# New orders for the first blocks and the last phases of a gated recurrence with a quantised FFN, with the last two tiles' h turned on TensorE

## The diff under test

The first phases of VectorE, ScalarE and GpSimd get orders of their own, as do the last two on every engine: the loop ends at phase 30 and the rest is written out, call by call, so the phases past the end, in which most calls were empty, are gone. The additions of bo to the residuals of tiles 0 and 1 move from the front of GpSimd's order to behind the steps of phase 0, and w_down is loaded ahead of bo. The weight sums are all on ScalarE; a clamp in f32 before the cast becomes a Relu in the cast and a trim of the bf16 weights behind it. Three steps of tiles 0 to 2 have their low parts on VectorE. The h of tiles 30 and 31 is turned by TensorE rather than by a DMA, that of tile 31 in halves, whose rounding and copying are split between ScalarE and VectorE. There are fewer filling matmuls (`keep_up`) at the start. The function `keep_up` had been called in the down products and behind two products of tile 0 too.

```diff
-SUM_AT = {(0, 0): 0, (0, 1): 2, (0, 2): 3, (0, 4): 4, (0, 6): 5}
-SUM_ON_VECTOR_AT = {(0, 0): 1}
-TOTAL_AT = {(0, 1): 0, (0, 4): 1, (0, 7): 2}
-CAST_AT = {(1, 0): 0, (1, 1): 1, (1, 2): 2, (1, 6): 3, (2, 1): 4, (2, 6): 5}
+SUM_AT = {(0, 0): 0, (0, 1): 1, (0, 2): 2, (0, 4): 3, (1, 1): 4, (1, 6): 5}
+TOTAL_AT = {(0, 2): 0, (0, 5): 1, (1, 7): 2}
+CAST_AT = {(0, 6): 0, (1, 0): 1, (1, 2): 2, (1, 4): 3, (2, 1): 4, (2, 2): 5}
 WEIGHTS_AT = {
-    (0, 2): (("mean", 0), ("inverse", 0)), (0, 3): (("round", 0),), (0, 4): (("clamp", 0),),
-    (0, 5): (("mean", 1), ("round", 1)), (0, 6): (("clamp", 1), ("inverse", 1)), (0, 7): (("round", 2),),
-    (1, 0): (("clamp", 2),), (1, 1): (("round", 3),), (1, 3): (("mean", 2),), (1, 5): (("clamp", 3), ("inverse", 2)),
-    (1, 6): (("round", 4),), (1, 7): (("clamp", 4),), (2, 0): (("round", 5),), (2, 2): (("clamp", 5),),
+    (0, 3): (("round", 0),), (0, 5): (("round", 1),), (0, 7): (("trim", 0),),
+    (1, 0): (("trim", 1),), (1, 1): (("round", 2),), (1, 3): (("round", 3), ("trim", 2)), (1, 5): (("trim", 3),),
+    (2, 1): (("round", 4),), (2, 3): (("round", 5),), (2, 5): (("trim", 4),), (2, 7): (("trim", 5),),
 }
-FIRST_PHASE, END_PHASE = -3, TILES + 5
+MEAN_BEFORE = {(0, 3): 0, (0, 7): 1, (2, 1): 2}
+KEPT_ON_VECTOR = {(0, 5), (1, 1), (2, 1)}
+FIRST_PHASE, LAST_PHASES = -3, 30
+END_TILE = TILES - 1
...
+        h_t = [b[:, :].bitcast(F16)[:, 0:HALF].rearrange("p (j n) -> p j n", j=JB // 2) for b in u_bank]
+        h_t_before = z_bank[0][:, :].bitcast(F16)[:, 0:INNER].rearrange("p (j n) -> p j n", j=JB)
...
+            if not steps_taken(tile, s) or (ops is nc.gpsimd and (tile, s) in KEPT_ON_VECTOR):
...
+                if not active(tile) or tile >= END_TILE - 1:
...
+            sp.dma_start(w_f32[2][:, :], w_down).then_inc(ffn_w[2], 16)
             sp.dma_start(bo_sb[:, :], bo.to_broadcast([P, DIM])).then_inc(bo_loaded, 16)
             load_residual(0)
             load_residual(1)
-            sp.dma_start(w_f32[2][:, :], w_down).then_inc(ffn_w[2], 16)
...
                 kept_full(pool, nc.gpsimd, p - 1, 6)
                 kept_low(pool, nc.gpsimd, p - 1, 6)
-                add_bias(p + 1)
+                if p > 0:
+                    add_bias(p + 1)
...
+                if p == 0:
+                    add_bias(0)
+                    add_bias(1)
...
+            def h_rounded_for_turn(tile):
+                after(act, h_scale_done, tile)
+                after(act, hq_done, tile - 1)
+                nc.scalar.activation(h_round[:, :], h[:, :], ACT.Copy, bias=MAGIC_16,
+                                     scale=h_scale[:, 0:1]).then_inc(h_round_done, 1)
+            def turned_before_last():
+                act.wait_ge(turned_for_last, 1)
+                after(act, down_done, END_TILE - 3)
+                nc.scalar.activation(hq_t[(END_TILE - 1) % 2][:, :, :], h_t_before, ACT.Copy,
+                                     bias=-F16_MAGIC).then_inc(before_last_done, 1)
+            def round_first_half(tile):
+                after(act, h_scale_done, tile)
+                act.wait_ge(turned_for_last, 1)
+                nc.scalar.activation(h_round[:, 0:HALF], h[:, 0:HALF], ACT.Copy, bias=MAGIC_16,
+                                     scale=h_scale[:, 0:1]).then_inc(h_half_round[0], 1)
+            def turned_first_half(tile):
+                act.wait_ge(h_half_turned[0], JB // 2)
+                after(act, down_done, tile - 2)
+                nc.scalar.activation(hq_t[tile % 2][:, 0:JB // 2, :], h_t[0], ACT.Copy,
+                                     bias=-F16_MAGIC).then_inc(hq_half_done[0], 1)
...
             def cast_weights(piece):
-                act.wait_ge(w_clamped, piece + 1)
-                nc.scalar.activation(w_half(w_q, piece // 2, piece % 2), w_half(w_f32, piece // 2, piece % 2), ACT.Copy,
-                                     bias=-MAGIC).then_inc(w_ready, 1)
+                act.wait_ge(w_rounded, piece + 1)
+                act.wait_ge(pool_const, 1)
+                nc.scalar.activation(w_half(w_q, piece // 2, piece % 2), w_half(w_f32, piece // 2, piece % 2), ACT.Relu,
+                                     bias=past_least[:, 0:1]).then_inc(w_raised, 1)
             def prepare(tile, s):
-                if (tile, s) == (-1, 3):
+                if (tile, s) == (-1, 6):
...
+            square(0)
+            halve_bias()
...
-                square(p + 2)
+                if p not in (-2, -1, 0):
+                    square(p + 2)
                 input(p + 1)
+                if p == -1:
+                    square(1)
                 if p != 0:
                     new_state(p, 0)
                 prepare(p, 0)
+                if p == 0:
+                    square(2)
                 silu_half(p - 2, 0)
                 new_state(p, 1)
...
+            h_rounded(26)
+            new_state(29, 2)
+            gate_tanh(30)
+            new_state(29, 3)
+            gate_in_units(30)
...
+            silu_half(30, 0)
+            h_rounded(29)
+            h_integers(29)
+            y_integers(31)
+            silu_half(31, 0)
+            silu_half(31, 1)
+            h_rounded_for_turn(30)
+            turned_before_last()
+            round_first_half(31)
...
-                if what == "clamp":
-                    dve.wait_ge(w_rounded, n + 1)
-                    nc.vector.tensor_scalar(w, w, MAGIC - 1.0, MAGIC + 1.0, ALU.max, ALU.min).then_inc(w_clamped, 1)
+                if what == "trim":
+                    w = w_half(w_q, m, n % 2)
+                    dve.wait_ge(w_raised, n + 1)
+                    nc.vector.tensor_scalar(w, w, 2.0, 1.0, ALU.min, ALU.subtract).then_inc(w_ready, 1)
...
+            def up_half(tile, n):
+                after(dve, u_done[n], tile)
+                after(dve, silu_done[n], tile)
+                after(dve, h_round_done, tile - 1)
+                half = slice(n * HALF, (n + 1) * HALF)
+                nc.vector.tensor_tensor(h[:, half], silu[:, half], u_bank[n][:, :],
+                                        ALU.mult).then_inc(up_done[2 * n + 1], 1)
+            def max_half(tile, n):
+                after(dve, up_done[2 * n + 1], tile)
+                after(dve, h_top_done, tile - 1)
+                nc.vector.tensor_reduce(h_max[:, n:n + 1], h[:, n * HALF:(n + 1) * HALF], AX.X, ALU.max,
+                                        apply_absolute_value=True).then_inc(h_max_done[2 * n + 1], 1)
+            def h_largest_of_halves(tile):
+                for n in range(2):
+                    after(dve, h_max_done[2 * n + 1], tile)
+                nc.vector.tensor_reduce(h_top[:, :], h_max[:, 0:2], AX.X, ALU.max).then_inc(h_top_done, 1)
+            def round_second_half(tile):
+                after(dve, h_scale_done, tile)
+                dve.wait_ge(turned_for_last, 1)
+                nc.vector.tensor_scalar(h_round[:, HALF:INNER], h[:, HALF:INNER], h_scale[:, :], MAGIC_16, ALU.mult,
+                                        ALU.add).then_inc(h_half_round[1], 1)
+            def turned_second_half(tile):
+                dve.wait_ge(h_half_turned[1], JB // 2)
+                after(dve, down_done, tile - 2)
+                nc.vector.tensor_scalar(hq_t[tile % 2][:, JB // 2:JB, :], h_t[1], -F16_MAGIC, None,
+                                        ALU.add).then_inc(hq_half_done[1], 1)
             def output(tile):
                 if not active(tile):
...
+            norm_stats(0, 1)
+            norm_mean(0, 1)
+            carry_over(0)
+            scan(0)
+            retained(0)
+            find_units()
+            norm_stats(1, 1)
+            norm_mean(1, 1)
+            carry_over(1)
+            make_units()
+            scan(1)
+            candidate(0)
+            retained(1)
+            clamp_z(0)
+            split_a()
+            norm_stats(2, 1)
+            norm_mean(2, 1)
+            carry_over(2)
+            kept_high(0, 1)
+            scan(2)
+            for p in range(0, LAST_PHASES):
+                if p > 0:
...
+            max_quarter(29, 1)
+            output(27)
+            h_largest(29)
+            h_clipped(29)
+            h_inverse(29)
+            h_scaling(29)
+            residual(31)
+            norm_stats(31, 2)
+            norm_mean(31, 2)
+            up_half(30, 1)
+            normed(31)
+            y_largest(31)
+            y_stepsize(31)
+            y_scaling(31)
+            y_rounded(dve, 31)
+            output(28)
+            up_half(30, 0)
+            max_half(30, 1)
+            gate_up_step(31)
+            max_half(30, 0)
+            h_largest_of_halves(30)
+            down_step(29)
+            h_clipped(30)
+            h_inverse(30)
+            h_scaling(30)
+            up_half(31, 0)
+            max_half(31, 0)
+            output(29)
+            down_step(30)
+            up_half(31, 1)
+            max_half(31, 1)
+            h_largest_of_halves(31)
+            h_clipped(31)
+            h_inverse(31)
```

(218 more changed lines are left out.)

243 lines of the change are left out of this document (192 added, 51 removed).

## The computation

```python
# attention part: 16 sequences, 256 steps, DIM 256, 16 heads of 16
def step(carry, xs):
    r, state = carry
    qt, kt, vt = xs                    # q = layernorm(x), k = v = ctx
    r = decay * r + kt * vt
    retained = (qt * r).reshape(B, D)
    inp = retained @ Wi.T + bi
    gate = jax.nn.sigmoid(inp @ Wg.T + bg)
    blended = gate * state + (1.0 - gate) * inp
    state = jnp.tanh(blended @ A.T + inp @ Bm.T)
    out = state @ Wo.T + bo
    return ((r, state), out)
x = x + scan(step)
# FFN on layernorm(x), INNER 1024: bitlinear quantises weights to -1, 0, 1 over their mean, and rows to 8 bits
gate = jax.nn.silu(_bitlinear(y, w_gate))
up = _bitlinear(y, w_up)
x = x + _bitlinear(gate * up, w_down)
```

## Where the time went without the edit

| What | us |
| --- | --- |
| time, median of 3 runs (405.14 to 405.92) | 405.31 |
| time of the profiled execution | 405.41 |
| span of the profiled execution | 403.3 |
| PE busy (92% of the span) | 370.6 |
| DVE busy (85%) | 343.7 |
| ACT busy (64%) | 259.8 |
| POOL busy (52%) | 209.3 |

### Its profile

One profiled execution on the slowest core, in us unless ns is written; L12 is line 12 of the kernel. 1 busy time (PEld: TensorE's weight loads), 2 busy tenths in 40 slices (PEclk: granted clock), 3 DMA queues, 4 the chain that ended last, 5 costly groups with the idle time before them and its releaser, 6 DMA issues.

```text
span 403.3 us, 16598 instructions
## 1 busy us (share of the span) xinstructions
PE 370.6 (92%) x5841; PEld 329.8 (82%) x5931; DVE 343.7 (85%) x1317; ACT 259.8 (64%) x692; POOL 209.3 (52%) x681
## 2 busy tenths in 40 slices
PE   5699899999999999999999999999999999998842
PEld 2588789899898999998998999999999998996421
DVE  4368798899998999999999999999999999988681
ACT  2276566677667666676677677666676677665532
POOL 2327666555566555565555656555655555544200
PEclk9889999999999999999999999999999999999685
DMA  7901012334342242333333323223434332211312
GB/s 264 388 14 42 2 42 67 67 83 80 80 68 69 69 53 69 80 82 80 80 83 80 80 66 71 64 60 67 82 80 80 82 54 54 30 43 26 65 43 65
DMA packets 54034, 30.83 MB, mean 76 GB/s; under 512 B 36416, under 2 KB 52928, under 8 KB 53568
## 3 DMA queue, kind: packets, MB, share of 16 engines
q1 hardware_dynamic: 53088, 28.46, 29.5%
q10 hardware_dynamic: 864, 1.31, 1.0%
HBM read 17.17 MB, written 4.19 MB: 53 GB/s over the span
## 4 chain that ended last, share of the span: by engine, by line
PE 77%; issue 5%; DVE 5%; POOL 4%; ACT 4%; DMA 3%; SPq 1%; another core or an unknown queue 1%; POOLq 0%; DVEq 0%
PE z_bank L890 26%; PE z_bank L942 13%; PE front L920 7%; PE down_bank L1038 7%; PE z_bank L976 6%; PE front L935 6%; PE u_bank L1022 5%; PE g_bank L1022 3%; DMA bo_sb<-bo 2%; POOL kept_lo L234 2%; PE front L987 1%; POOL kept L226 1%; ACT state L378 1%; PE g_bank L1000 1%; ACT silu L453 1%
## 5 line engine op out<-in xcount | busy, mean ns | idle before, releaser
L226 POOL TENSOR_TENSOR kept<-state,scaled_gate 128x32 f32<-128x32 f32 x223 | 59.1, 265 | 119.9 <-ACT state L378 118.7
L378 ACT ACTIVATE state<-z_bank 128x32 f32<-128x32 f32 x256 | 50.5, 197 | 94.5 <-PE z_bank L890 90.2
L890 PEld LDWEIGHTS z_bank<-kept_hi,a_part 128*128 128x128 f16 x2040 | 83.1, 96 | 22.2 <-DVE kept_hi L641 9.0
L890 PE MATMUL z_bank<-kept_lo,a_part 128*128 128x16 f16 x2040 | 90.6, 170 | 2.4 <-POOL kept_lo L234 1.7
L890 PE MATMUL z_bank<-kept_hi,a_part 128*128 128x16 f16 x2040 | 89.3, 170 | 3.6 <-DVE kept_hi L641 1.8
L890 PEld LDWEIGHTS z_bank<-kept_lo,a_part 128*128 128x128 f16 x2040 | 68.6, 96 | 9.4 <-POOL kept_lo L234 3.2
L234 POOL TENSOR_TENSOR kept_lo<-kept,kept_hi 128x32 f16<-128x32 f32 x223 | 57.8, 259 | 27.9 <-DVE kept_hi L641 14.6
L641 DVE TENSOR_TENSOR kept_hi<-state,scaled_gate 128x32 f16<-128x32 f32 x255 | 49.3, 193 | 19.4 <-ACT state L378 15.6
L1038 PE MATMUL down_bank<-w_q,hq_t 128*128 128x256 bf16 x256 | 57.8, 279 | 8.0 <-DVE x_out L831 4.1
L453 ACT ACTIVATE silu<-g_bank,gu_step 128x512 f32<-128x512 f32 x64 | 44.0, 688 | 16.9 <-remote 12.8
L774 DVE TENSOR_TENSOR h<-silu,u_bank 128x256 f32<-128x256 f32 x128 | 53.1, 417 | 1.2 <-ACT h_round L461 0.6
(11 more groups left out here) (93 smaller groups left out, 712.8 us busy)
## 6 DMA issues: line engine op xcount, KB each, us to landing
x_in<-x SPq DMA_DIRECT2D x32, 128.0 KB, 2.2
ctx_in<-ctx_t SPq DMA_DIRECT2D x32, 128.0 KB, 2.5
x_res<-x SPq DMA_DIRECT2D x32, 128.0 KB, 2.1
out<-x_out SPq DMA_DIRECT2D x32, 128.0 KB, 1.7
w_f<-w_gate SPq DMA_DIRECT2D x1, 1024.0 KB, 8.0
w_f<-w_up SPq DMA_DIRECT2D x1, 1024.0 KB, 9.5
w_f<-w_down SPq DMA_DIRECT2D x1, 1024.0 KB, 10.9
hq_t<-hq SPq DMA_TRANSPOSE x32, 3.2
```

Source lines behind the costliest of these rows:

```text
L226: ops.tensor_tensor(kept[:, :, :], state_before(eng, tile, s), scaled_gate[tile % 2][:, :, s, :], ALU.mult).then_inc(kept_done[s], 1)
L378: nc.scalar.activation(state[tile % 2][:, :, s, :], z[tile % 2][:, :, s, :], ACT.Tanh, scale=z_scale).then_inc(state_done[s], 1)
L890: last = nc.tensor.matmul(z[tile % 2][:, n, s, :], a_part[part][:, k, n * P:(n + 1) * P], kept_part[:, k, :], start=False, stop=True, skip ...
```

## A guess before measuring

The prediction took the kernel as one serial chain of 256 recurrence steps, TensorE nearly always busy in steady state, and costed only head and tail: 4 + 1 + 0.5 + 3.5 + 0.5 = 9.5 us less, so 395.8 us, range 392.8 to 399.5.

## Timing with the edit

Change in run time: -1.5%.

The changed kernel takes 399.5 us (median of 4 runs, 399.14 to 400.3) against 405.51 us before (405.14 to 405.92): a ratio of 0.9846, with a 95% interval of 0.9829 to 0.9863, or 6.0 us less.

What follows compares the result with a forecast made beforehand.

Steps and rivals of the forecast that it cites:

- Bias addition: Head: with the bias additions moved away, the products follow tile 0's candidate at once, 14.80 instead of 18.85; about 4.0 us won.
- Earlier first ret: Head: the first ret, at 8.18 us, no longer queues behind tile 1's statistics; counted as 1 us won.
- Weight preparation: First tiles: the rearranged weight preparation keeps three engines full either way; counted as 0.5 us won.
- Tail: End: half a rounding, TensorE turns and half a copy replace 5.29 us, winning 3.5; earlier output products and reordered h work, perhaps 0.5.
- The way to a slower kernel: First two tiles: fewer fillers leave TensorE at its lower clock, sixteen steps 0.7 us longer, 11 us, about 407; slower: chance 0.04.

## Afterwards

### Why the prediction was off in size

The forecast was 395.8 us (9.5 us less); the time is 399.5 us (6.0 us less), at the upper bound of the range that was given. That it doesn't lie beyond the bound is partly luck, as single runs went from 399.14 to 400.3 us. The direction, the cause in the head and the tail were right, and one step failed: that rearranging the weight preparation in tiles 0 to 2 would win 0.5 us. It cost 4.5 us, more than half of what the head had won.

**The main cause of what was measured.** The gain comes mostly from the tail. With the head changed and the tail left as it was, the kernel took 403.38 us; with both, 399.5: 3.9 us of the 6.0. The head brings the first state from 21.91 to 14.03 us, 7.88 us earlier, but the last state starts only 1.5 us earlier (375.71 against 377.21). From tile 3 on the lead stays as it is (1.40 us there, 1.50 at the last state), as the forecast had it for the long steady part. It is lost in tiles 0 to 2, and most of it in tiles 1 and 2 (3.91 us, of which about 1.2 are two steps at the lower clock). There the new preparation of a weight piece goes from VectorE (round) to ScalarE (cast with a Relu) and back to VectorE (trim), and the tables put a trim, or a cast, so soon behind its source that the engine stands still in its own order, in front of the next recurrence step. VectorE waited 4.4 us at three trims and ScalarE 1.25 us at one cast. With three trims and that cast put one or two steps later, and nothing else changed, the kernel took 393.51 us, and the last state started 6.0 us earlier than before; in tiles 1 and 2 the lead then grew by 0.74 us. The other 2.57 us are lost in tile 0, where VectorE waits 2.22 us for the input of tile 3. Loading that input earlier left the time at 399.02 us, and at 393.6 us with the trims and the cast moved as well, so no time was won by it.

**Bias addition, 4.0 us: right, in cause and size, for the head.** The forecast was that moving the additions of bo lets the products of tile 0's candidate follow it at once. In the kernel before, GpSimd idled 10.36 us ahead of the first bias addition, and the normalised input of tile 1, which TensorE's order puts ahead of those products, waited behind it. Moving the two additions alone in the old kernel gave 400.88 us against 405.44, products that start 3.96 us earlier (14.89 instead of 18.85), and a first state 4.55 us earlier, of which 4.38 reach the last state. In the changed kernel this lead is among those that are lost in tiles 0 to 2.

**Earlier first ret, 1 us: right in cause, too small.** It started at 6.07 us instead of 8.18, 2.1 us earlier, and no longer behind the statistics of tile 1. The first state was then 7.88 us earlier, where 5 us were forecast for these two steps. Some of that is chance: it is 7.3 to 7.9 us in the three profiles in which the first eight products of the input weights took 1.13 us, and 6.1 to 6.4 in the three in which they took 2.05 (1.93 in the kernel before).

**Weight preparation, 0.5 us won: the step that failed.** The forecast took it as work that keeps three engines full either way (a clamp in f32 of 0.75 us gives way to a trim of 0.43) and overlooked the order: the clamp needed only VectorE's own rounding, the trim needs ScalarE's cast, which stands behind a state. A look at where each table puts the cast and its trim would have shown it: piece 1 has both at step 0 of tile 1. In place of 0.5 us won, the lead at the last state was 1.50 us, and 6.01 with the trims and the cast moved: 4.5 us lost. With them moved, tiles 1 and 2 win 0.74 us over the kernel before, so the 0.5 us could be had.

**Tail, 4.0 us: right, with a spread.** The tail was to gain 3.5 us by turning the last h on TensorE and 0.5 by its new order. From the last rounding's start to the last down products 5.37 us became 2.17, a gain of 3.2; neither the turn nor the new order was run by itself. The kernels timed with old and new tail behind the new head give 3.9. Behind the last state it is 26.1 us before and 21.6 after, at granted clocks of 0.70 and 0.69, but 24.5 us (old tail) and 21.3 us (new tail) in two profiles that were both granted 0.80: a gain of 3.2 to 4.5 us.

**The way to a slower kernel: a small price, and its cause not shown.** The forecast feared that fewer filling matmuls would leave TensorE at its lower clock for two tiles, sixteen steps of 0.7 us more each, 11 us in all. The row that it read this from covers 20 to 30 us, in which the kernel before takes its first five states, and not two tiles; and no row stood behind the 0.7 us. In the changed kernel TensorE was granted 0.66 from 20 to 30 us, where it had 0.87. The two steps from 24.26 to 28.50 us, at 0.50, took 2.32 and 1.92 us, where the kernel with the early load had 1.54 and 1.31 at 1.00. So 0.7 us a step was about right, but the low stretch lasted from 22 to 29 us and not for sixteen steps. With all fillers back the clock was 1.00 from 20 to 30 us and 0.83 in the next 10, and the time 398.07 us: 1.4 us by the medians, with overlapping intervals. With the few fillers it was 1.00 from 20 to 30 us too, in the kernel with the early load, so the runs don't show that the fillers decide it.

**What stays open.** Of the 6.0 us that the later trims and cast bring over the changed kernel, 4.5 are there at the last state. The other 1.5 lie in the tail, which has the same instructions in both. They go along with the clock: 0.69 was granted behind the last state in the changed kernel and 0.91 in the other, and the last eight down products took 1.88 and 1.33 us. Why the clock there differs from run to run wasn't tried.

### What to carry to other kernels

When an operation on one engine is split so that it goes to another and back, count the waits as well as the work: put each half so far behind its source that it never stands in front of the chain that sets the time. An earlier start is worth only what is left of it where the kernel reaches its steady rate, so compare the two traces step by step there and not at the first step. And look for the smallest edit that gives the gain: here two moved additions won 4.6 us by themselves, and four moved entries of the tables 6.0 us over the changed kernel.

### What the runs showed of the hardware

**TensorE's clock falls behind some standstills.** In the changed kernel TensorE idled 1.42 us up to 20.28 us, while VectorE waited for a load, and the two 5 us windows from 20 to 30 us were granted 0.71 and 0.60. With the inputs of tile 3 loaded earlier they were granted 1.00, and the two windows around and behind the next standstill, of 1.95 us up to 32.69 us at the trim of piece 1, were granted 0.64 and 0.68. But the same standstill in the changed kernel, 1.95 us up to 32.93 us, was followed by 1.00 up to 50 us: which gap costs the clock differed between these runs, and the runs don't show why. Behind the first gap work ran at the lower of the two levels, 1.2 GHz (0.50 granted): six candidate products took 1.63 us at 24.5 us, and 0.91 us at 11.66. The Trainium skill, page "TensorE: Matmul & The Clock Gate", section "What's actually happening", says that "the default state is throttled, and activity releases the throttle"; the trace agrees for two of these three gaps (0.60 and 0.64, and 1.00 again under work) and not for the third.

**Early matmuls can be slow while the granted clock reads 1.00.** The clock reads 1.00 from 5 to 10 us in all six profiles with the new head, yet the same eight products of the input weights took 1.13 us in three of them and 2.05 us in the others. The ratio, 1.8, is that of the six candidate products at the two levels (1.63 and 0.91 us), but no row shows at which level these products ran.

**GpSimd's additions slow VectorE.** While GpSimd added bo to two residuals, VectorE's operations on two tensors took longer (timeline of the changed kernel):

```profile
...
21.81 1.60 POOL L335 TENSOR_TENSOR x_res<-x_res,bo_sb 128x256 f32<-128x256 f32 x2
...
22.19 0.63 DVE L830 TENSOR_TENSOR cand<-fresh,inp 128x256 f32<-128x256 f32 x1 [0.78 <-ACT fresh L470]
...
22.74 0.72 DVE L764 TENSOR_TENSOR kept_hi<-state,scaled_gate 128x32 f16<-128x32 f32 x1
...
24.70 0.24 DVE L764 TENSOR_TENSOR kept_hi<-state,scaled_gate 128x32 f16<-128x32 f32 x1
...
```

The candidate took 0.63 us where it took 0.43 at 11.09, and the high part 0.72 us, where the median of its 255 is 0.19. The other five profiles with the new head have the same at this place, 0.63 to 0.64 and 0.71 to 0.72 us. The Trainium skill, page "GPSIMD Engine Reference", section "1. Specifications", says that GpSimd shares its SBUF interfaces with VectorE, and that there is contention with VectorE's instructions that have two SBUF inputs; the trace agrees, with 0.72 against 0.19 us.
